# Two PSUM banks for the slot outputs, another order in the drain slots, and the last store in two pieces

**Profiler page.** The page is one execution under the profiler, slowest core; times in us unless marked ns, Lnnn a source line. Parts: engine busy times, 40 slices in busy tenths (PEclk is TensorE's granted clock), DMA queues, the critical chain, the costliest instruction groups (busy, mean ns, idle before and its releaser), DMA issues.

```text
span 1036.5 us, 20300 instructions
## 1 busy us (share of the span) xinstructions
PE 866.1 (84%) x5940; PEld 350.2 (34%) x5940; DVE 783.3 (76%) x2345; ACT 724.0 (70%) x1041; POOL 749.4 (72%) x1195
## 2 busy tenths in 40 slices
PE   4479999788888888888889798888888978896875
PEld 2222333233333232323334233323332323354553
DVE  6666789787887787877887688788786954577755
ACT  0268878778686858686777678686868796853664
POOL 4997899786878778786878687878877842435544
PEclk9679999998989899999999899999999989998998
DMA  4353545364746455455646364646564658286993
GB/s 115 78 106 77 102 94 111 77 133 106 133 112 125 99 113 123 101 127 106 138 87 129 74 132 112 126 97 129 113 115 105 127 117 159 67 226 195 292 360 108
DMA packets 328022, 130.78 MB, mean 126 GB/s; under 512 B 280032, under 2 KB 323840, under 8 KB 327936
## 3 DMA queue, kind: packets, MB, share of 16 engines
q1 hardware_dynamic: 317152, 120.23, 52.5%
q10 hardware_dynamic: 10784, 9.58, 2.9%
HBM read 37.49 MB, written 25.17 MB: 60 GB/s over the span
## 4 chain that ended last, share of the span: by engine, by line
POOL 26%; issue 25%; PE 21%; ACT 13%; DVE 12%; DMA 1%; POOLq 1%; SPq 1%; ACTq 0%; DVEq 0%
POOL rn L507 8%; ACT res L662 7%; PE coll_ps L853 6%; PE f L879 4%; PE score L836 3%; POOL xr L580 3%; PE f L976 2%; POOL rstd L507 2%; POOL yrstd L507 2%; PE b L931 2%; POOL xrn L507 2%; PE b L879 1%; PE score L1080 1%; ACT res L773 1%; DVE obn L1552 1%
## 5 line engine op out<-in xcount | busy, mean ns | idle before, releaser
L662 ACT ACTIVATE res<-score 128x1024 f32<-128x1024 f32 x512 | 490.1, 1028 | 136.0 <-PE score L836 135.4
L507 POOL TENSOR_TENSOR rn<-sums,minus_half 128x32 f32<-128x32 f32 x64 | 360.5, 5632 | 30.3 <-DVE sums L1247 30.3
L853 PE MATMUL coll_ps<-res,vpad 128*32 128x512 f32 x2048 | 271.2, 609 | 0.0
L836 PE MATMUL score<-stack 64*128 64x512 f16 x1024 | 178.0, 401 | 72.7 <-ACT res L662 71.7
L836 PEld LDWEIGHTS score<-stack 64*128 64x128 f16 x1024 | 38.5, 94 | 243.6 <-ACT res L662 194.9
L879 PE MATMUL f<-wqk_hi,zT 128*128 128x512 f16 x256 | 91.4, 399 | 0.0
L513 POOL TENSOR_TENSOR yvar<-ymv,ln_eps 128x1 f32<-128x1 f32 x64 | 14.7, 230 | 100.0 <-DVE ymv L1308 99.2
L879 PE MATMUL f<-wv_hi,zT 128*128 128x272 f16 x256 | 69.0, 329 | 20.6 <-DVE v_raw L1227 18.8
L1243 DVE TENSOR_REDUCE sums<-sqg 128x32 f32<-128x512 f32 x64 | 43.6, 682 | 49.9 <-ACT sqg L708 49.9
L853 PEld LDWEIGHTS coll_ps<-res,vpad 128*32 128x32 f32 x2048 | 45.1, 109 | 87.0 <-issue 67.0
L507 POOL TENSOR_TENSOR xrn<-xss,minus_half 128x1 f32<-128x1 f32 x64 | 39.1, 610 | 47.8 <-DVE xss L1337 47.8
(11 more groups left out here) (184 smaller groups left out, 1750.0 us busy)
## 6 DMA issues: line engine op xcount, KB each, us to landing
xs<-in_L_attn_x_dram SPq DMA_DIRECT2D x64, 128.0 KB, 3.0
xr<-in_L_attn_x_dram SPq DMA_DIRECT2D x64, 128.0 KB, 2.3
x_scratch<-x SPq DMA_DIRECT2D x64, 128.0 KB, 2.1
combine_scratch<-combT SPq DMA_DIRECT2D x16, 512.0 KB, 3.5
out_dram<-res ACTq DMA_DIRECT2D x16, 512.0 KB, 4.5
stack<-x_scratch SPq DMA_DIRECT2D x8, 512.0 KB, 5.7
stack<-combine_scratch SPq DMA_DIRECT2D x8, 512.0 KB, 6.3
res<-x_scratch SPq DMA_DIRECT2D x8, 512.0 KB, 6.4
```

The source lines that it names most:

```text
L507: return nc.gpsimd.tensor_tensor(dst, src, minus_half[:, 0:n], ALU.pow)
L662: nc.scalar.activation(res[:, u, 2 * t:2 * t + 2, :], score_ps[t][:, :, :], ACT.Sigmoid, bias=-THRESH * SHARP, scale=SHARP).then_inc(sig_d ...
L836: last = nc.tensor.matmul(score_ps[t][:, odd, :], stack[rows, b % 2, 1, pair, k * P:(k + 1) * P], stack[rows, b % 2, 0, pair, :], start=Tr ...
L853: last = nc.tensor.matmul(coll_ps[32 * q:32 * q + 32, :], vpad[:, b % 2, k, pair, HD * odd:HD * odd + 2 * HD], res[:, 2 * (w // 2) + q // ...
```

**Old kernel.**

- median of three runs: 1042.21 us
- profiled execution, its own time: 1038.26 us
- its span: 1036.5 us
- PE busy: 866.1 us (84%)
- DVE busy: 783.3 us (76%)
- ACT busy: 724.0 us (70%)
- POOL busy: 749.4 us (72%)
- chain that ended last, by engine: POOL 26%, issue 25%, PE 21%, ACT 13%, DVE 12%
- first matmul of `output_layer` (L1067): 914.0 us
- last issue of a store of the output (L776): 1033.0 us

**Computes.**

```python
xn = _layernorm(x, ln_gamma, ln_beta)
logits = jnp.einsum('bnd,des->bnes', _l2norm(xn, -1) * scale, _l2norm(mu, 0))
dispatch = jax.nn.softmax(logits, axis=1)
combine = jax.nn.softmax(logits.reshape(B, N, E * S), axis=-1).reshape(B, N, E, S)
slot_in = jnp.einsum('bnd,bnes->besd', xn, dispatch)
h = jax.nn.gelu(jnp.einsum('besd,edh->besh', slot_in, w1) + b1[None, :, None, :], approximate=False)
slot_out = jnp.einsum('besh,ehd->besd', h, w2) + b2[None, :, None, :]
out = jnp.einsum('besd,bnes->bnd', slot_out, combine)
result = _layernorm(x + out)
```

**Change tried.** Slot outputs of odd batches go to `score_ps[1][:, 0, :]` in place of `f0`, so that `output_layer(b)` waits for the split of batch b - 2 where it waited for b - 1; the output projections of the last four chunks, which took that bank for even chunks, all use `b0`. In drain slots TensorE runs `combine(n-1)` ahead of `output_layer(n)`, ScalarE `normalise_out(n-2)` ahead of `slot_out_hi(n)`. VectorE takes `out_moments(n-1)` right after the second half of the residual, and `slot_out_lo(n)` after the first step of the second norm. GpSimd runs `out_stats(n-1)` between `output_norm(c)` with the addition of `bo` and the last power (`xrn`) of the same slot, where it ran at the end of the slot. The last batch is stored in two pieces of two row tiles, each issued after its two normalisations.

```diff
         def wo_bank(c):
-            return score_ps[1][:, 0, 0:D] if c >= WO_TAIL and c % 2 == 0 else b0[:, 0:D]
+            return b0[:, 0:D]
...
+        slot_ps = [f0, score_ps[1][:, 0, :]]
...
                 def slot(i, s):   # GpSimd
...
+                    if s > NCH:
+                        end_stage(end_step(s))
                     c = s - 5
                     if chunk_ok(c):
                         pool.wait_ge(xss_clamped, per_slot(i, c + 1))
...
-                    if s >= NCH:
-                        end_stage(end_step(s))
...
                 def normalise_out(b):
...
+                    pieces = 1 if b < B - 1 else 2
+                    each = TC // pieces
+                    for first in range(0, TC, each):
+                        for t in range(first, first + each):
+                            nc.scalar.activation(out_sb[:, b % 4, t, :], y2[:, b % 2, t, :], ACT.Identity,
+                                                 scale=orstd[:, b % 2, t:t + 1], bias=oshift[:, b % 2, 1, t:t + 1]).then_inc(out_ready, 1)
+                        act.wait_ge(out_ready, TC * b + first + each)
+                        act.dma_start(out_rows[b * T + first * P:b * T + (first + each) * P, :].rearrange("(t p) d -> p t d", p=P),
+                                      out_sb[:, b % 4, first:first + each, :]).then_inc(out_stored[b % 4], 16)
 
                 def end_stage(n):   # ScalarE
+                    in_drain = n <= end_step(LAST)
+                    if in_drain and batch_ok(n - 2):
+                        normalise_out(n - 2)
                     if batch_ok(n):
                         slot_out_hi(n)
-                    if batch_ok(n - 2):
+                    if not in_drain and batch_ok(n - 2):
                         normalise_out(n - 2)
...
                     if c >= WO_TAIL:   # TensorE, output_projection
-                        if c == WO_TAIL + 1:
+                        if c == WO_TAIL:
                             pe.wait_ge(log_step, LOGITS_TAIL)
                             pe.wait_ge(logT_copied, LOGT_TAIL)
-                        if c >= WO_TAIL + 1:
-                            pe.wait_ge(y_step, 3 * (c - 2) + 1)
+                        pe.wait_ge(y_step, 3 * (c - 1) + 1)
...
                     if b == 0:   # TensorE, output_layer
                         pe.wait_ge(b2_step, 6)
-                    else:
-                        pe.wait_ge(so_split, b)
+                    if b >= 2:
+                        pe.wait_ge(so_split, b - 1)
+                    dst = slot_ps[b % 2]
...
                 def end_stage(n):   # TensorE
+                    in_drain = n <= end_step(LAST)
+                    if in_drain and batch_ok(n - 1):
+                        combine(n - 1)
                     if batch_ok(n):
                         output_layer(n)
-                    if batch_ok(n - 1):
+                    if not in_drain and batch_ok(n - 1):
                         combine(n - 1)
...
                 def drain_slot(s):   # VectorE
...
                     if batch_ok(n - 1):
                         residual_out(n - 1, 0)
-                    if batch_ok(n):
-                        slot_out_lo(n)
                     if chunk_ok(c):
                         first_norm(None, c)
                     if batch_ok(n - 1):
                         residual_out(n - 1, 1)
+                        out_moments(n - 1)
                     if j == 2 and batch_ok(b - 2):
                         column_max(None, b - 2)
                     if chunk_ok(c):
                         second_norm(None, c, 0)
+                    if batch_ok(n):
+                        slot_out_lo(n)
                     if chunk_ok(s - 6):
                         scale_logits(None, s - 6)
...
-                    if batch_ok(n - 1):
-                        out_moments(n - 1)
```

More of the change, by code:

```diff
@@ L764, in slot_out_hi @@
                         act.wait_ge(comb_ready_ps, 2 * (b - 1))
-                    nc.scalar.activation(so_parts[:, b % 2, :, 0, :], f0[:, :].rearrange("p (k d) -> p k d", k=KC), ACT.Copy,
+                    nc.scalar.activation(so_parts[:, b % 2, :, 0, :], slot_ps[b % 2][:, :].rearrange("p (k d) -> p k d", k=KC), ACT.Copy,
                                          scale=SO_SCALE).then_inc(so_hi, 1)
@@ L790, in _ @@
                 for k in range(4):
-                    act.wait_ge(out_stored[k], 16 * B // 4)
+                    act.wait_ge(out_stored[k], 16 * (B // 4 + (1 if k == (B - 1) % 4 else 0)))
             @block.tensor
@@ L1061, in output_layer @@
                         pe.wait_ge(b2_step, 6)
-                    else:
-                        pe.wait_ge(so_split, b)
+                    if b >= 2:
+                        pe.wait_ge(so_split, b - 1)
+                    dst = slot_ps[b % 2]
                     for k in range(KC):
-                        nc.tensor.matmul(f0[:, k * D:(k + 1) * D], pick[:, k, :], b2_parts, start=True, stop=False)
+                        nc.tensor.matmul(dst[:, k * D:(k + 1) * D], pick[:, k, :], b2_parts, start=True, stop=False)
                         for q in range(4):
-                            last = nc.tensor.matmul(f0[32 * q:32 * q + 32, k * D:(k + 1) * D], hidden(4 * k + q)[:, b, :, :],
+                            last = nc.tensor.matmul(dst[32 * q:32 * q + 32, k * D:(k + 1) * D], hidden(4 * k + q)[:, b, :, :],
                                                     w2s[:, 4 * k + q, :], start=False, stop=True, tile_position=(0, 32 * q))
@@ L1525, in slot_out_lo @@
                     dve.wait_ge(so_hi, b + 1)
-                    nc.vector.scalar_tensor_tensor(out=so_parts[:, b % 2, :, 1, :], in0=f0[:, :].rearrange("p (k d) -> p k d", k=KC),
+                    nc.vector.scalar_tensor_tensor(out=so_parts[:, b % 2, :, 1, :], in0=slot_ps[b % 2][:, :].rearrange("p (k d) -> p k d", k=KC),
                                                    scalar=SO_SCALE, in1=so_parts[:, b % 2, :, 0, :],
```

**After the run.** New time over old: 1.0037, so close to no change.

The changed kernel took 1044.22 us (median of 20 runs, 1041.67 to 1047.89), the kernel before 1041.17 us (median of 20, 1034.13 to 1044.86). The ratio is 1.0037, with a 95% interval of 1.0025 to 1.0049: slower by 3.9 us. The forecast was 1035.0 us.

What follows compares the result with a forecast made beforehand. It took a VectorE-GpSimd loop to bound drain slots still carrying a chunk. Gains of 4, 2, 2 and 0.3 us made 8.3, less about 1 for full transfers, leaving about 7.2: 1035.0 us, between 1030.0 and 1040.5.

Steps and rivals of the forecast that it cites:

- The loop between VectorE and GpSimd: Drain slots still carrying a chunk: up to 4.4 us a slot leaves the loop, 2 us counted for each of two.
- Earlier statistics: From 957.40 to 968.00 us: ScalarE's normalisation no longer waits on late statistics ahead of the softmax exponentials, about 2 us gained.
- the second bank: Drain slots: takes away TensorE's wait for the low part, 7.6 us in five waits, of which 2 us counted.
- Full transfers: From 957 us: transfers already full (share 1.02) and combinations ask for loads sooner, so about 1 us taken off the gain.
- The split of the last store: End of kernel: the store can start after half of 2.07 us of normalisations, one more issue between, 0.3 us gained.
- The adverse case: Last drain slots: one serial loop, five slots each about 0.8 us longer, giving 1046 us; slower by over 0.2%: 0.08.
- first gains: The gains counted first in the sum, 2 us in each of two chunk-carrying drain slots; 1046 us supposed they fail.

**Why the prediction was wrong.**

The forecast was 1035.0 us, 7 us faster; the kernel became 3.9 us slower (ratio 1.0037, 1.0025 to 1.0049).

**The main cause: in the late drain slots (69 to 73) the new order makes TensorE stand still ahead of four of five combinations, its clock falls, and three slow combinations lie on the loop that sets the slots.** A combination is 24 matmuls that need the slot outputs of a batch in two float16 parts: the high part, made by ScalarE, and the low part, made by VectorE. With the order of these slots put back on TensorE, ScalarE and VectorE, the kernel took 0.9985 of the one before (0.9973 to 0.9998), 5.4 us less than the changed one. In the changed kernel the combination is first in TensorE's slot and needs the low part, which VectorE makes behind the moments of the batch before. TensorE stood still for 4.4, 2.5 and 2.9 us, and the same 24 matmuls behind it took 4.06, 4.42 and 5.28 us at a granted clock of 0.67, 0.61 and 0.50, where 0.50 is 1.2 GHz; at 1.00, which is 2.4 GHz, they take 2.78. With those waits and one of 1.5 us filled by 80 useless matmuls and the order left as changed, every combination of these slots took 2.78 us and the kernel 0.9983 of the one before (0.9973 to 0.9994): 5.6 us returned, against 5.4 us of excess read from the trace. The kernel before has slow combinations as well (3.21 and 3.86 us, 1.5 us of excess), so some 4 us of that excess are new.

The Trainium skill ("TensorE: Matmul & The Clock Gate", section "HAM oscillation — how this bites in real kernels") describes short bursts of matmuls between waits that each start at the low clock. The trace agrees in part: the combinations behind the waits of 4.4, 2.5 and 2.9 us are the slow ones, and one behind 1.5 us stayed at 2.78 us. But the length of the one wait ahead does not decide it. With the late order put back on all engines a combination behind 2.86 us took 2.78 us (first row), and with it put back on TensorE and ScalarE alone one behind 1.65 us took 4.45 us (second row, of another execution):

```profile
948.97 2.78 PE L1087 MATMUL score<-vpad,res 128*128 128x256 f16 x24 [2.86 <-issue]
...
978.89 4.45 PE L1087 MATMUL score<-vpad,res 128*128 128x256 f16 x24 [1.65 <-issue]
```

Point by point:

- *The loop between VectorE and GpSimd bounds the slots that carry a chunk; taking the moments and statistics of the output out of it returns 2 us in each of two slots, 4 us.* The mechanism was right: the statistics no longer stand between two first roots on the chain, and VectorE's own work fills it there. From the first slot output to the last chunk's first root (a power that GpSimd takes for the first LayerNorm) it took 26.4 us after 32.0, 5.6 us less. But 3.3 of them were given back at once: in slot 69 TensorE has the combination of batch 3 (4.4 us of wait and 4.06 us at the low clock) and the slot output ahead of the last logits and the slot inputs of batch 14, which so started only 2.3 us earlier, measured from the first slot output. I had followed the gain on the engines where it arose and not through TensorE's order.
- *Earlier statistics return 2 us between 957 and 968 us, and the second bank 2 us of TensorE's 7.6 us wait for the low part.* Here the step failed: 4 us were counted as a gain, and this stretch lost 6.0 us. The wait changed its place: the slot output no longer waits for the low part, but the combination does, for 11.3 us in all between 944 and 1000 us. From the slot inputs of batch 14 to those of batch 15 it took 31.5 us after 25.5. With only the clock repaired, by filling the waits, it is 27.1; with the late order put back on all engines, where no combination of the stretch is slow, it is 22.7. So the clock and the order itself cost 4.4 us each here, in one traced execution each; over the whole kernel the two edits return about the same. One piece of the order's part is visible in the changed kernel: ScalarE, with the normalisation first, waited 4.0 us for GpSimd's statistics before 977.16, so the high part came at 979.78 although its slot output had ended at 978.32.

```profile
977.16 2.07 ACT L777 ACTIVATE res<-vpad,oshift,orstd 128x256 f32<-128x256 f32 x4 [4.00 <-POOL oshift L624]
...
979.78 0.60 ACT L766 ACTIVATE vpad<-score 128x512 f16<-128x512 f32 x1 [0.55 <-ACT res L777]
```

- *Left out of the sum: the bank of the output projections.* The change takes the score bank from chunk 60, and TensorE waits in slot 64 for a copy of the logits that ScalarE does behind gelus (2.1 us), with the hidden layers queued behind it. The first slot output came 17.9 us after the last score matmul in place of 14.5. With chunk 60 alone put back on that bank the ratio was 1.0014 (1.0001 to 1.0027), 2.4 us of the loss. The line stood in the diff, and I had read only the wait on the step before.
- *Full transfers take off 1 us.* Not seen as a cause: over the late slots the DMA share was 0.90 in the changed kernel, 0.92 with the old late order and 1.00 with the waits filled, and the last two are the faster ones.
- *The split of the last store returns 0.3 us.* From the start of the last normalisation to the end of the span it is 5.3 us after 5.6, as said; it was not run by itself, and 0.3 us is less than the timed ratios resolve.
- *The adverse case named the serial loop of low part, combination, residual and moments, at 0.8 us more in each of five slots.* The loop was there, but the price was taken at the full clock: I had not counted that in a loop which makes TensorE wait its matmuls can take up to twice as long (5.28 us against 2.78). I had also set the whole case against first gains that fail, while the measured loss came although they held. That, and the missing term of slot 64, is why 1044 us lay outside 1030.0 to 1040.5.

That the loop is more than one chain of VectorE and TensorE was shown by a miss: with the low part taken early in the late slots and the rest as changed, the kernel took 1059.47 us (1.0166). There the second residual half and the moments wait for ScalarE's high part, ScalarE for GpSimd's statistics, and these for the moments: 10.3 us a slot.

With the late slots in the old order and chunk 60 on its old bank, while the two banks, the early statistics of slots 66 to 68 and the split store stayed, the kernel took 1035.55 us, 0.9931 of the one before (0.9919 to 0.9943). So the parts on which the forecast rested can bring about a gain of that size; the new order in the slots where it is not needed, and one bank, cost more than that. That this ratio is the forecast's is luck: in its trace the slots up to the last chunk's root gained 5.5 us where 4 had been counted, the stretch behind the slot inputs of batch 14 gained 3.4 where 4 less 1 had been counted, and 3.2 us were lost between the two, for which no term stood.

**What to carry to other kernels.**

When an order is changed for the sake of some slots, check it in every slot that shares the code: ahead of which wait each engine's first operation stands, and what is queued behind it. Price a loop that makes TensorE stand still with the matmul durations of the low clock as well (here 2.78 against 5.28 us for the same 24), and if such a loop is suspected, fill the wait with useless matmuls: here that parted the clock from the order. Fill the waits of the kernel before as well, which was not done here; it has slow combinations of its own. A buffer given to a new user has an old one, and the wait that the old one inherits belongs in the sum.

**What was not expected of the hardware.**

Adding work made the kernel faster: 80 extra matmuls, put where TensorE had stood still for 11.3 us, took 5.6 us off. In the changed kernel the next combination began at 1.2 GHz after 2.5 us of standing still, ran whole at it after 2.9 us, and ran at 2.4 GHz after 1.5 us. Other runs break that row: a combination behind 2.86 us ran at 2.4 GHz throughout (2.78 us), and one behind 1.65 us took 4.45 us at a mean granted clock of 0.62. So which wait of 1.6 to 2.9 us makes the next matmuls slow could not be told from its length.
